# A transformed 3x3 convolution chain: end terms formed by ScalarE and accumulating transfers, one end plane in three rounded products, 36 history rows

## The edit

The end terms of later layers (layer 1 to 7) were one VectorE subtraction. Now ScalarE writes the negated planes into `end_terms`, a transfer issued by GpSimd with an accumulating write adds the neighbouring columns in place, and ScalarE then overwrites the edge columns as before. Layer 0 keeps VectorE's subtraction. For all tasks ScalarE then rounds the odd-product plane (`end_terms[:, 1]`) into `end_hi` and writes the rounded negation into `end_lo` by a copy scaled by -1; a second accumulating transfer adds the unrounded terms, so that `end_lo` holds the remainder. The product with that plane, `product(t, 3, ...)`, becomes three f32r products with rounded taps, remainders and both parts of the terms; the other end product stays f32 and now comes first. Rounded taps and remainders are computed while the weights are prepared, and nine blocks of 128x128 weights are streamed for each task in place of six, in a ring of two in place of three. The history buffer has 36 rows in place of 39, and the preparation's scratch covers nine of them in place of seven.

```diff
 WIDE_UNTIL = 80
-HIST = 39
-SCRATCH_ROWS = 7
+HIST = 36
+SCRATCH_ROWS = 9
 LOCKSTEP = 28
...
 SLOT_US = 7.5
-W_RING = 3
+W_RING = 2
 STEP_US = 1.04
...
-        end_weight = [sb(f"end_weight{b}", [128, 6, 128]) for b in range(W_RING)]
-        end_weights = nc.dram_tensor("end_weights", (L, 128, 6 * 128), f32, kind="Internal").ap()
+        end_weight = [sb(f"end_weight{b}", [128, 9, 128]) for b in range(W_RING)]
+        end_weights = nc.dram_tensor("end_weights", (L, 128, 9 * 128), f32, kind="Internal").ap()
         w_hi = [sb(f"w_hi{l}", [128, 6, 128], f32r) for l in range(L)]
...
         end_terms = [sb(f"end_terms{b}", [128, 2, PLANE]) for b in range(DEPTH)]
+        end_hi = [sb(f"end_hi{b}", [128, PLANE], f32r) for b in range(2)]
+        end_lo = [sb(f"end_lo{b}", [128, PLANE], f32r) for b in range(2)]
         first_product = sb("first_product", [128, PLANE])
...
         for name, size in (("identity", 128), ("middle", 256), ("halves", 512), ("outer", 128),
-                           ("half_middle", 128), ("conv_b", 128), ("w1", 128), ("w2", GATES * 2 * R), ("staged", 2 * 6 * 128),
+                           ("half_middle", 128), ("conv_b", 128), ("w1", 128), ("w2", GATES * 2 * R), ("staged", 2 * 12 * 128),
                            ("w_raw", 2 * C * TAPS)):
...
         halves = pieces["halves"].rearrange("p (b m o) -> p b m o", b=2, m=2)
-        staged = pieces["staged"].rearrange("p (b k o) -> p b k o", b=2, k=6)
+        staged = pieces["staged"].rearrange("p (b k o) -> p b k o", b=2, k=12)
         conv_bias_raw = pieces["conv_b"][0:L, :]
...
         end_formed = sem("end_formed")
+        end_negated = sem("end_negated")
+        end_summed = sem("end_summed")
         edges_formed = sem("edges_formed")
+        end_rounded = sem("end_rounded")
+        end_rested = sem("end_rested")
         first_done = sem("first_done")
...
+        def firsts_till(t):
+            return sum(u.layer == 0 for u in TASKS[:t.number + 1])
+        def laters_till(t):
+            return t.number + 1 - firsts_till(t)
         def wait_x(eng, t):
...
                     sp.wait_ge(edges_formed, freed.number + 1)
-                    sp.wait_ge(end_formed, freed.number + 1)
+                    sp.wait_ge(end_formed, firsts_till(freed))
                 sp.dma_start(x_in[i % X_RING][:, :], x[i].rearrange("c h w -> c (h w)")).then_inc(
...
             def store_weights(l):
-                sp.wait_ge(w_gathered, 3 * (l + 1))
-                sp.dma_start(end_weights[l], staged[:, l % 2].rearrange("p k o -> p (k o)")).then_inc(
+                sp.wait_ge(w_ready, 3 * (l + 1))
+                sp.dma_start(end_weights[l], staged[:, l % 2, 3:12].rearrange("p k o -> p (k o)")).then_inc(
                     w_stored[l % 2], 16)
...
             store_weights(0)
-            for n in range(2):
-                stream(AT[n])
+            stream(TASKS[0])
             for slot in range(SLOTS):
...
                         store(k)
-                if n is not None and n % 3 == 2:
-                    store_weights(n // 3)
-                if AT.get(slot + 2):
-                    stream(AT[slot + 2])
+                m = round_in(slot - 2)
+                if m is not None and m % 3 == 2:
+                    store_weights(m // 3)
+                if AT.get(slot + 1):
+                    stream(AT[slot + 1])
             for k in range(2):
...
                     pairs = ((w_hi[l], hi), (w_lo[l], hi), (w_hi[l], lo))
+                elif m == 3:
+                    w, hi, lo = end_weight[t.n % W_RING][:, :, :].bitcast(f32r), end_hi[t.n % 2], end_lo[t.n % 2]
+                    pairs = ((w[:, 3:6], hi), (w[:, 6:9], hi), (w[:, 3:6], lo))
                 else:
...
                         mm = nc.tensor.matmul(
-                            bank[:, o0 * HALF:o1 * HALF], w[:, 3 * (m % 2) + row, :],
-                            terms[:, m % 2, (o0 + row - 1) * HALF:(o1 + row - 1) * HALF],
+                            bank[:, o0 * HALF:o1 * HALF], w[:, (3 * m if m < 2 else 0) + row, :],
+                            (terms if m == 3 else terms[:, m % 2])[:, (o0 + row - 1) * HALF:(o1 + row - 1) * HALF],
                             start=fresh and row == 1 and k == 0, stop=row == 2 and k == len(pairs) - 1,
...
-            def even_end(t):
-                pe.wait_ge(end_formed, t.number + 1)
+            def odd_end(t):
+                some(pe, end_formed, firsts_till(t))
                 pe.wait_ge(edges_formed, t.number + 1)
...
                 pe.wait_ge(w_streamed[t.n % W_RING], 16 * sum(u.n % W_RING == t.n % W_RING for u in TASKS[:t.number + 1]))
-                product(t, 3, sum_bank(t))
-            def odd_end(t):
-                product(t, 2, diff_bank(t)).then_inc(conv_done, 1)
+                product(t, 2, diff_bank(t))
+            def even_end(t):
+                pe.wait_ge(end_rounded, t.number + 1)
+                pe.wait_ge(end_rested, 16 * (t.number + 1))
+                product(t, 3, sum_bank(t)).then_inc(conv_done, 1)
...
                 if prev is not None:
+                    odd_end(prev)
                     even_end(prev)
-                if prev is not None:
-                    odd_end(prev)
                 if lead:
...
                     act.wait_ge(w_stored[l % 2], 16 * (l // 2))
-                nc.scalar.activation(staged[:, l % 2, r], taps[:, 2, :], ACT.Copy)
-                nc.scalar.activation(staged[:, l % 2, 3 + r], taps[:, 0, :], ACT.Copy)
+                nc.scalar.activation(staged[:, l % 2, 3 + r], taps[:, 2, :], ACT.Copy)
+                nc.scalar.activation(staged[:, l % 2, r], taps[:, 0, :], ACT.Copy)
                 nc.scalar.activation(middle[:, n % 2, :], taps[:, 1, :], ACT.Copy).then_inc(w_gathered, 1)
...
                 act.wait_ge(w_formed, n + 1)
+                nc.scalar.activation(staged[:, l % 2, 6 + r].bitcast(f32r), staged[:, l % 2, r], ACT.Copy)
                 nc.scalar.activation(w_hi[l][:, r:6:3, :], halves[:, n % 2], ACT.Copy).then_inc(w_rounded, 1)
...
+            def wait_older(t):
+                if t.layer > 1:
+                    act.wait_ge(attended, t.older.attending + 1)
+                else:
+                    act.wait_ge(relu_done, t.older.number + 1)
+            def negate(t):
+                some(act, conv_done, done_by(t.n - DEPTH))
+                wait_older(t)
+                nc.scalar.activation(end_terms[t.n % DEPTH][:, :, :], planes(history(t.older)), ACT.Copy,
+                                     scale=-1.0).then_inc(end_negated, 1)
             def form_edges(t):
                 some(act, conv_done, done_by(t.n - DEPTH))
...
                 if t.layer:
-                    if t.layer > 1:
-                        act.wait_ge(attended, t.older.attending + 1)
-                    else:
-                        act.wait_ge(relu_done, t.older.number + 1)
+                    wait_older(t)
+                    act.wait_ge(end_summed, 16 * laters_till(t))
                     src = view(history(t.older), HALF - 1, [[PLANE - HALF + 1, 2], [HALF, H]])
...
                 nc.scalar.activation(edge, src, ACT.Copy, scale=-1.0).then_inc(edges_formed, 1)
+            def round_end(t):
+                some(act, conv_done, done_by(t.n - 2))
+                some(act, end_formed, firsts_till(t))
+                act.wait_ge(edges_formed, t.number + 1)
+                terms = end_terms[t.n % DEPTH][:, 1, :]
+                nc.scalar.activation(end_hi[t.n % 2][:, :], terms, ACT.Copy)
+                nc.scalar.activation(end_lo[t.n % 2][:, :], terms, ACT.Copy, scale=-1.0).then_inc(end_rounded, 1)
...
                     joint_relu(quad)
+                if near is not None and near.layer:
+                    negate(near)
+                if cur is not None:
+                    round_end(cur)
                 if behind and behind.layer and slot > SCRATCH_FREE:
...
                 dve.wait_ge(w_rounded, n + 1)
+                nc.vector.tensor_tensor(staged[:, l % 2, 9 + r].bitcast(f32r), staged[:, l % 2, r],
+                                        staged[:, l % 2, 6 + r], ALU.subtract)
                 nc.vector.tensor_tensor(w_lo[l][:, r:6:3, :], halves[:, n % 2], w_hi[l][:, r:6:3, :].bitcast(f32),
...
                 some(dve, conv_done, done_by(t.n - DEPTH))
-                if t.layer:
-                    both = history(t.older)
-                    nc.vector.tensor_tensor(
-                        view(end_terms[t.n % DEPTH][:, :, :], 0, [[PLANE + 1, 2], [HALF, H], [1, HALF - 1]]),
-                        view(both, 1, [[PLANE - 1, 2], [HALF, H], [1, HALF - 1]]),
-                        view(both, 0, [[PLANE + 1, 2], [HALF, H], [1, HALF - 1]]),
-                        ALU.subtract).then_inc(end_formed, 1)
-                    return
                 even, odd = source(t)
...
                     maximum(behind)
-                if near is not None:
+                if near is not None and near.layer == 0:
```

(20 more changed lines are left out.)

## What the kernel has to compute

```python
# x: (32, 128, 28, 28) f32; conv_w: (8, 128, 128, 3, 3); L = 8 layers, C = 128, R = 32
for idx in range(L):
    x = relu(conv3x3_same(x, conv_w[idx]) + conv_b[idx])
    seq = x.mean((-2, -1))
    ht, ct = _dsu(seq, ht, ct, p)            # two linear layers, sigmoid and tanh
    if idx != 0:
        hx, cx = ht[0], ct[0]                # the state of image 0 serves every image
        k = k * _dsu(k, hx, cx, p)[0]
        v = v * _dsu(v.mean((-2, -1)), hx, cx, p)[0][..., None, None]
    # attention: q = x.mean((-2, -1)); w = softmax(q . k / sqrt(C))
    # x = x + sum_t w_t * v_t; k and v grow by q and the new x
return x
```

## The kernel as it stood

| | before |
|---|---|
| median of 3 runs (lowest to highest) | 2126.11 us (2124.03 to 2128.16) |
| the profiled execution's own time, its span | 2122.56 us, 2120.5 us |
| PE busy | 1998.8 us, 94% |
| PEld busy | 1541.2 us, 73% |
| DVE busy | 1741.6 us, 82% |
| ACT busy | 944.1 us, 45% |
| POOL busy | 723.6 us, 34% |
| chain that ended last | PE 67%, DVE 21%, POOL 5%, issue 4%, ACT 2% |
| DMA over the span | 63 GB/s, the hardware queue 20.7% of the 16 engines |
| idle of ACT ahead of the exponential L814 | 476.0 us, ended by DVE neg_max L979 |

### Profiler output for the unedited kernel

The page is one execution under the profiler, slowest core; times in us unless marked ns, Lnnn a source line. Parts: engine busy times, 40 slices in busy tenths (PEclk is TensorE's granted clock), DMA queues, the critical chain, the costliest instruction groups (busy, mean ns, idle before and its releaser), DMA issues.

```text
span 2120.5 us, 30622 instructions
## 1 busy us (share of the span) xinstructions
PE 1998.8 (94%) x9179; PEld 1541.2 (73%) x9179; DVE 1741.6 (82%) x3131; ACT 944.1 (45%) x2987; POOL 723.6 (34%) x1298
## 2 busy tenths in 40 slices
PE   8999996879999999999999999999999999999975
PEld 7777764557777777777777777777777777777754
DVE  5566776698888898888988888898888877889998
ACT  4554432333444444444444444444444444444432
POOL 2343322333333333333333333333333333333331
PEclk9999997999999999999999999999999999999997
DMA  5321110111122112222221222222222222111111
GB/s 164 102 90 60 53 38 23 53 53 60 61 68 68 60 61 68 68 66 63 69 67 60 60 68 68 68 68 68 62 64 62 68 75 61 53 54 60 53 45 38
DMA packets 49556, 136.33 MB, mean 64 GB/s; under 512 B 6314, under 2 KB 6388, under 8 KB 49396
## 3 DMA queue, kind: packets, MB, share of 16 engines
q1 hardware_dynamic: 49396, 134.38, 20.7%
HBM read 118.37 MB, written 15.99 MB: 63 GB/s over the span
## 4 chain that ended last, share of the span: by engine, by line
PE 67%; DVE 21%; POOL 5%; issue 4%; ACT 2%; DMA 0%; DVEq 0%; ACTq 0%; POOLq 0%; SPq 0%
PE banks L550 64%; DVE hist_all L1004 10%; DVE banks L1004 4%; DVE banks L937 2%; POOL mid_lo L1129 2%; DVE end_terms L964 1%; DVE mid_terms L957 1%; PE banks L655 1%; POOL state L1122 1%; DVE mid_terms L958 1%; POOL state L1120 1%; PE banks L600 1%; PE banks L643 1%; DVE factors L987 1%; POOL taken L1102 0%
## 5 line engine op out<-in xcount | busy, mean ns | idle before, releaser
L550 PE MATMUL banks<-end_terms,end_weight 128*128 128x378 f32 (+1 forms) x3072 | 1042.7, 489 | 2.5 <-DVE banks L937 2.3
L1129 POOL TENSOR_TENSOR mid_lo<-mid_terms,mid_hi 128x392 fp32r<-128x392 f32 x512 | 541.8, 1079 | 933.4 <-ACT mid_hi L744 870.1
L550 PEld LDWEIGHTS banks<-end_terms,end_weight 128*128 128x128 f32 x3072 | 575.7, 191 | 347.7 <-issue 10.3
L550 PE MATMUL banks<-mid_hi,w_hi 128*128 128x378 f32 (+1 forms) x1536 | 623.6, 406 | 82.0 <-POOL mid_lo L1129 54.7
L550 PE MATMUL banks<-mid_hi,w_lo 128*128 128x378 f32 (+1 forms) x1536 | 524.2, 341 | 0.0
L550 PE MATMUL banks<-mid_lo,w_hi 128*128 128x378 f32 (+1 forms) x1536 | 523.8, 341 | 0.0
L550 PEld LDWEIGHTS banks<-mid_hi,w_hi 128*128 128x128 f32 x1536 | 294.8, 192 | 135.1 <-issue 49.2
L1004 DVE SCALAR_TENSOR_TENSOR hist_all<-hist_all,factors 128x784 f32<-128x784 f32 x352 | 384.1, 1091 | 7.3
L841 ACT ACTIVATE banks<-banks,conv_bias 128x784 f32<-128x784 f32 x217 | 192.4, 887 | 391.6 <-PE banks L550 391.5
L937 DVE TENSOR_TENSOR banks<-first_product,banks 128x392 f32<-128x392 f32 x256 | 145.6, 569 | 254.8 <-PE banks L550 250.5
L1004 DVE SCALAR_TENSOR_TENSOR banks<-hist_all,factors,banks 128x784 f32<-128x784 f32 x327 | 339.1, 1037 | 6.1
(11 more groups left out here) (88 smaller groups left out, 1259.0 us busy)
## 6 DMA issues: line engine op xcount, KB each, us to landing
end_weight<-end_weights SPq DMA_DIRECT2D x256, 384.0 KB, 3.0
x_in<-in_x SPq DMA_DIRECT2D x32, 392.0 KB, 3.6
out<-hist_all SPq DMA_DIRECT2D x32, 392.0 KB, 4.1
hist_all<-in_L_conv_conv_w SPq DMA_DIRECT2D x8, 576.0 KB, 4.8
end_weights<-hist_all SPq DMA_DIRECT2D x8, 384.0 KB, 4.8
hist_all<-in_L_conv_ih_w SPq DMA_DIRECT2D x1, 48.0 KB
hist_all<-in_L_conv_hh_w SPq DMA_DIRECT2D x1, 48.0 KB
hist_all<-in_L_conv_conv_b SPq DMA_DIRECT2D x1, 4.0 KB
```

The costliest lines, as they stand in the source:

```text
L550: mm = nc.tensor.matmul(bank[:, o0 * HALF:o1 * HALF], w[:, 3 * (m % 2) + row, :], terms[:, m % 2, (o0 + row - 1) * HALF:(o1 + row - 1) * H ...
L1129: nc.gpsimd.tensor_tensor(mid_lo[t.n % 2][:, m, :], mid_terms[t.n % 2][:, m, :], mid_hi[t.n % 2][:, m, :].bitcast(f32), ALU.subtract).then ...
```

## On the chip

Change in run time: +2.6%.

The changed kernel takes 2179.97 us (median of 4 runs, 2172.26 to 2186.70) beside 2125.07 us for the kernel before in the same comparison. The ratio is 1.0257, with a 95% interval of 1.022 to 1.0294: the change makes the kernel 2.6% slower. The profiled execution took 2186.7 us.

What follows compares the result with a forecast made beforehand. The prediction took TensorE to bound the kernel in the steady stretch. From 2126 us it took 120 for shorter matmuls, added 20 for lost rows and 15 for late remainders, edges and weights: 2041 us, range 2005 to 2120.

Steps and rivals of the forecast that it cites:

- TensorE bounds the kernel: Steady stretch: TensorE is busy 395.26 of 400 us, VectorE 346, so shortening TensorE's queue shortens the slot.
- the condition attached to it: Steady stretch: a shorter TensorE queue shortens the slot only as long as no other queue takes over.
- The saving of 0.47 us a task: TensorE's odd-plane end product: six f32 matmuls, 2.03 us, become nine f32r, 1.55 us; about 120 us over 256 tasks.
- fits, partly into its wait for the maximum: ScalarE's queue: negation and two half-size copies add some 1.9 us a slot to 3.8, and fit.
- VectorE loses 0.91 us for 224 tasks: VectorE's work: 0.91 us less for 224 tasks, off the path in the steady stretch, helping where last layers' attention piles up.
- have most of a slot to land: The two accumulating transfers: time enough to land; the nearest row, a 384 KB store, lands in 4.8 us.
- The one sentence on the other side: Transfers and GpSimd's issuing delay edge copies and remainders, holding TensorE about 1 us a slot beyond the saving: 2230 us; slower 0.20.
- The three rows: Before the first image is through: three fewer history rows let about three tasks fewer run, costing 20 us.
- The allowance of 15 us: Whole kernel: 15 us added for late remainders and edges and for more preparation of weights.

## Afterwards

### Why the prediction was wrong

The forecast was 2041 us, faster than before; the kernel takes 2180 us and is slower than the 2125 us before.

**The main cause.** The change puts a negation and two copies (844, 518 and 516 ns as listed, 1.59 us from the first start to the exponential) into ScalarE's queue ahead of the exponential, and two transfer issues of 1.23 and 1.28 us (2.2 us together) into GpSimd's queue ahead of the gates and remainders. Both queues run in order, and both lead back to TensorE within the slot. Without the transfers the kernel took 2135.6 us, with the copies cut to one column 2134.8 us, and with both 2086.0 us, beside 2180.0 us with everything in place. That is 94 us for the copies and transfers, as much as TensorE's whole saving of about 97 us. About 14 us of it go with the data moved: with the same issues and a thirtieth of the data the kernel took 2166.2 us. The rest goes with the copies, the issues and their places in the queues. In the 94 us is also a lower granted clock behind TensorE's stops: TensorE was busy at the lower level for about 110 us in the changed kernel, for 64 us with transfers out and copies cut and for 52 us in the kernel before, and by half of the difference it makes up an estimated 23 us of the 94. No run holds it apart. The ledger has 5 us for the rows and, as the remainder, about 53 us of the saving that do not arrive even without copies and transfers: -97 + 94 + 5 + 53 = 55 us slower.

**That TensorE bounds the kernel, so that a shorter TensorE queue shortens the slot.** TensorE's busy share was right, but the condition attached to it was not met: other queues took over. Undisturbed, TensorE's slot did shrink. From the start of one second middle product to the next it was 7.25 us before and is 6.87 us after, and the shortest slots between 700 and 1900 us went from 7.00 to 6.65 us (timelines of TensorE, before and then after):

```profile
1357.11 0.63 PE L550 MATMUL banks<-mid_hi,w_hi 128*128 128x392 f32 x1
...
1364.36 0.63 PE L550 MATMUL banks<-mid_hi,w_hi 128*128 128x392 f32 x1
```
```profile
1530.01 0.34 PE L567 MATMUL banks<-mid_hi,w_hi 128*128 128x392 f32 x1
...
1536.88 0.34 PE L567 MATMUL banks<-mid_hi,w_hi 128*128 128x392 f32 x1
```

**The saving of 0.47 us a task.** It measures 0.38 us in such slots, 97 us over 256 tasks and not 120. The forecast took an f32 matmul's pace from nine listed ones with the last one's full, overlapping duration; the distance between whole slots is the better measure.

**That ScalarE's new work "fits, partly into its wait for the maximum".** This is the step that failed. ScalarE has the time in sum: it was 47% busy before (3.6 us a slot, where the forecast had 3.8) and is 64% busy now in the even stretch. But its idle time lay at other places of its queue than the new work. In slots with a joint gate the gate's copies, the negation and the roundings all stand between the maximum and the exponential, and VectorE waits 2.54 us there. VectorE's waits for the exponential come to 177 us over the run, where they were 12 us before; with the copies cut to one column they are 116 us, so some 61 us of them are the copies'. GpSimd, whose transfers wait for the same negation, starts its remainders 8.3 us into such a slot where it was 6.2 us, and TensorE stops for them: 121 us over the run, 55 us before. Moving the exponential ahead of the negation and both copies is no way out: that kernel took 2487 us, because the negation, its transfer and the edge copy then need the whole slot (7.7 us in the slot looked at), and ScalarE waits 296 us for transfers over the run, where it was 17 us. The exponential between the negation and the two copies was not tried.

**That VectorE loses 0.91 us for 224 tasks.** The subtractions took 204 us, and half of that came back as waits. They had filled the time in which ScalarE computes the exponential. With them gone, VectorE waits at the same place even when no copies stand in the way: 114 us over the run with the copies cut and the transfers out, where it was 12 us before. What these waits cost the kernel was not isolated by a run.

**That the transfers "have most of a slot to land".** Mostly they land in time, 4.5 and 5.0 us after their issue in the median, and the edge copies wait for them 15 times, 17 us in all. Some are late: one took 9.25 us, and TensorE stopped 2.66 us behind it. The chain that ended last runs through the first transfer at 19 places, 91 us or 4% of the span. What was left out is the issuing. It holds GpSimd for about 2.2 us a slot, the two overlapping a little, whatever they carry. With both transfers cut to 14 and 7 KB the kernel still took 2166.2 us, so of the 44 us of the transfers 14 go with the data and 30 with the issues. The one sentence on the other side named GpSimd's issuing, late remainders and edge copies, and 2230 us. It had the direction, and the remainders are where TensorE mostly stops; the edge copies are a small part. Its sum does not come out: 1 us a slot beyond the saving is 256 us over 256 tasks, and not the 104 us between 2126 and 2230. The measured 55 us are 0.2 us a task.

**The three rows and the preparation.** 36 rows alone make the kernel before 5 us slower, not 20. The allowance of 15 us for late remainders and edges and for the weights stands against 94 us.

**What is left.** With transfers out and copies cut, TensorE's 97 us less the 5 us of the rows should have given 92 us, and 39 came (2086.0 us beside 2125.1 us). The chain of that kernel has VectorE at 30%, up from 21%, and its slots in the even stretch take 7.41 us, 0.25 us less than before where TensorE needs 0.38 us less. A likely reason is the attention, which takes one to seven steps of 1.03 us with the layer, in bursts that a shorter TensorE slot no longer covers. This is argued from the trace and not shown by a run, and the cause of these 53 us stays open.

**Two instructions that block each other.** VectorE's sum of two planes takes 0.56 us alone. In a slot of the changed kernel with a joint gate it took 1.25 and 1.38 us, both while GpSimd was busy for 2.3 us with its remainders. Over the whole kernel the mean of the first of the two sums rose from 684 to 811 ns and that of the second stayed (689 and 686 ns), 28 us of VectorE's time in all. The Trainium skill, page "SBUF — State Buffer", section "SBUF: two separate sides", describes a port pair that an operation of VectorE with two SBUF inputs and one of GpSimd that reads SBUF hold by turns, each for the whole instruction. The slot described agrees: the first sum is listed from 0.2 us after the start of GpSimd's first remainder to 0.3 us after TensorE starts on that remainder. The traces do not show how much of the 94 us this makes.

### What to carry to other kernels

Idle time of an in-order queue is not a budget: before moving work to an engine, find the place in its queue where it will stand, and ask which hand-over comes right behind it. An instruction that fills the wait for another engine is partly free: of the 204 us of subtractions taken from VectorE here, 103 us came back as waits, with nothing else in the way. When the bounding engine gets 5% shorter and the next was busy for 87% of the time, as here, less than half of the saving may arrive: with copies and transfers out, 44 of 97 us did, the 39 us gained and 5 us for the rows.

### What the runs showed of the hardware that was not expected

An accumulating transfer issued by GpSimd holds that engine for 1.23 us (391 KB) and still 1.23 us with 14 KB, and its landing goes only from 4.5 to 2.5 us. For 391 KB the estimate from the Trainium skill, page "DMA: Bandwidth & Descriptors", section "Anatomy of one DMA — SWDGE (gpsimd) path" (about 2.0 us and the bytes at 436 GB/s), is 2.9 us. The trace differs with 4.5 us, and the measurement decides; with 14 KB it has 2.5 us for an estimate of 2.0 us.

A gate operation of GpSimd right behind an issue is slow: the gates' first product (`taken`) had a median of 0.30 us between 700 and 1900 us before, and has 1.12 us after; its 1.16 us at 1365.10 begin while the second issue, of 1.41 us from 1364.52, is still running. Without the transfers the median is 0.30 us again, and with a thirtieth of their data it is 1.13 us: it goes with the issue and not with what is moved.

TensorE's granted clock fell to its lower level right behind a stop of 2.66 us, and six f32 matmuls that took 2.17 us at full clock took 4.17 us there.
